# Pre-norm linear attention with a sign-weight layer on 8 cores: the front of the pipeline in another order, and TensorE's waits set ahead of the attention products

**Profiler page.** One profiled execution on the slowest core, in us unless ns is written; L12 is line 12 of the kernel. 1 busy time (PEld: TensorE's weight loads), 2 busy tenths in 40 slices (PEclk: granted clock), 3 DMA queues, 4 the chain that ended last, 5 costly groups with the idle time before them and its releaser, 6 DMA issues.

```text
span 667.9 us, 14027 instructions; the slowest of 8 cores (660.0 to 667.9 us)
## 1 busy us (share of the span) xinstructions
PE 629.9 (94%) x4634; PEld 307.3 (46%) x4634; DVE 471.9 (71%) x793; ACT 360.1 (54%) x602; POOL 60.9 (9%) x111
## 2 busy tenths in 40 slices
PE   3899898989989999999999999999999999999998
PEld 1335454444434444444444444444444444444443
DVE  4148877877748777777877777788777777876674
ACT  4337774866425565455556644555664455565321
POOL 7100000100000000000000000000000000000000
PEclk9999998989989999999999999999999999999999
DMA  9999998786796866767966676667686666644664
GB/s 185 181 185 189 165 184 126 136 156 154 133 143 119 162 152 153 168 136 118 165 162 153 145 174 126 154 133 170 146 151 166 136 147 145 122 119 109 168 135 157
DMA packets 179365, 100.59 MB, mean 151 GB/s; under 512 B 161760, under 2 KB 162016, under 8 KB 179296
## 3 DMA queue, kind: packets, MB, share of 16 engines
q1 hardware_dynamic: 161328, 43.60, 40.7%
q0 software_dynamic: 17968, 56.11, 33.5%
HBM read 53.81 MB, written 16.78 MB: 106 GB/s over the span
## 4 chain that ended last, share of the span: by engine, by line
PE 81%; DMA 9%; DVE 3%; issue 2%; SPq 2%; ACT 1%; POOL 1%; DVEq 0%; ACTq 0%; POOLq 0%
PE R L180 72%; DMA wv<-wvT 5%; DMA lnAT<-lnA 3%; PE R L246 3%; PE R L299 2%; PE R L272 1%; PE R L287 1%; SPq L1058 1%; PE R L223 1%; DMA kT<-phi 1%; PE R L290 1%; SPq L1056 1%; ACT qk L842 1%; DVE phi L635 1%; DMA xs<-x 1%
## 5 line engine op out<-in xcount | busy, mean ns | idle before, releaser
L180 PE MATMUL R<-wo,YT 128*128 128x512 bf16 x512 | 117.5, 383 | 0.3 <-ACT Asb L866 0.3
L180 PE MATMUL R<-wq,lnAT 128*128 128x512 bf16 x464 | 108.2, 388 | 5.0 <-DMA lnAT<-lnA 5.0
L821 ACT CAST qk<-R 128x512 bf16<-128x512 f32 x64 | 36.7, 589 | 137.6 <-PE R L180 132.1
L180 PE MATMUL R<-wv,lnAT 128*128 128x512 bf16 x464 | 104.9, 379 | 1.2 <-ACT qk L827 1.2
L180 PE MATMUL R<-wk,lnAT 128*128 128x512 bf16 x464 | 104.9, 379 | 0.3 <-ACT Asb L866 0.3
L180 PE MATMUL R<-wf,lnBT 128*128 128x512 bf16 x448 | 101.3, 379 | 0.0
L595 DVE TENSOR_TENSOR rot<-qk,tabS_s 128x2048 bf16<-128x2048 bf16 x32 | 39.2, 1226 | 75.0 <-ACT qk L827 74.6
L180 PEld LDWEIGHTS R<-wq,lnAT 128*128 128x128 bf16 x464 | 45.9, 100 | 62.1 <-issue 10.5
L180 PEld LDWEIGHTS R<-wo,YT 128*128 128x128 bf16 x512 | 48.7, 99 | 55.4 <-issue 2.9
L866 ACT CAST Asb<-R 128x512 bf16<-128x512 f32 x128 | 65.7, 599 | 15.2 <-PE R L246 15.0
L180 PEld LDWEIGHTS R<-wv,lnAT 128*128 128x128 bf16 x464 | 45.3, 98 | 55.9 <-issue 1.7
(11 more groups left out here) (76 smaller groups left out, 700.8 us busy)
## 6 DMA issues: line engine op xcount, KB each, us to landing
xs<-x POOLq DMA_DIRECT2D x30, 512.0 KB, 5.6
xr<-x POOLq DMA_DIRECT2D x29, 512.0 KB, 5.4
out<-xr POOLq DMA_DIRECT2D x28, 512.0 KB, 3.0
wq<-wqT POOLq DMA_DIRECT2D x4, 512.0 KB, 15.5
wk<-wkT POOLq DMA_DIRECT2D x4, 512.0 KB, 23.3
wv<-wvT POOLq DMA_DIRECT2D x4, 512.0 KB, 33.1
wo<-woT POOLq DMA_DIRECT2D x4, 512.0 KB, 44.3
wf<-wfT POOLq DMA_DIRECT2D x4, 512.0 KB, 26.6
```

Of the source, the lines that this page charges most:

```text
L180: m = pe.matmul(bank(b), lhs[:, k, :], w[:, k * D + half * 512:k * D + half * 512 + 512], start=(k == 0), stop=(k == 7))
L821: ac.copy(qk[c % 3][:, half * 512:half * 512 + 512], bank(b + half)).then_inc(a_q, 1)
```

**Old kernel.**

| what | value |
|---|---|
| time, median of 3 runs | 668.95 us (667.23 to 670.07) |
| profiled execution, its own time | 669.86 us |
| span of its slowest core (core 4); of all cores | 667.9 us; 660.0 to 667.9 us |
| TensorE matmul busy | 629.9 us (94%), 4634 instructions |
| VectorE, ScalarE busy | 471.9 us (71%), 360.1 us (54%) |
| TensorE on the chain that ended last | 81% |
| mean granted clock of cores 0 to 7 | 0.997, 0.987, 0.999, 0.990, 0.990, 0.995, 0.992, 0.997 |
| first TensorE instruction starts | 8.71 us |

**Task.**

```python
def block(x, Wq, Wk, Wv, Wo, weight):          # x: (8, 4096, 1024), one sequence per core
    h = layernorm(x)
    q, k, v = h @ Wq.T, h @ Wk.T, h @ Wv.T     # 16 heads of 64
    q, k = phi(rope(q)), phi(rope(k))          # phi(t) = elu(t) + 1
    # at each step t, for each head:
    #   K_sum += k_t ; KV += outer(k_t, v_t)
    #   y_t = (q_t @ KV) / max(q_t . K_sum, 1e-6)
    x = x + concat_heads(y) @ Wo.T
    return x + layernorm(x) @ sign(weight).T
```

**Modification.**

- The q and k projections of chunk 3 are made in banks 6 and 7, between the weight slices of the first three chunks; its v projection stays behind them. `ln_transpose(3)` moves ahead.
- For chunks 0 to 3 the rotary products, exponential and feature of q and of k are separate units of half the width (`unit`), all q ones first; the transposed q of chunks 0 and 1 and the transposed k are evicted by ScalarE alone, both banks in one instruction (`t_evict_all`).
- x of chunks 0 to 3 is loaded once, by SyncE, into the buffers `xr` that the residual uses; before, it was loaded into `xs` and once more into `xr`. The load of x of chunk 4 stands ahead of the last `wv` slice.
- 14 products of zeros (`KVs[0]`) run ahead of the first transposition, and 5 behind it; the first slice of `wq` goes to chunk 0 before chunk 1 is transposed. The buffer `zero` goes, and `from_state(0)` too, whose state is zero.
- The iterations start at chunk 6, with no sign layer in the first.
- In every iteration the waits of `update`, `scores` and `from_chunk` stand ahead of the second half of the v projection.

```diff
+V_FIRST = {2: 0, 0: 1, 1: 2}
+def qk_done(c, half=1):
+    return 2 * c + half + 1
+def v_rank(c):
+    return V_FIRST.get(c, c)
+def v_done(c, half=1):
+    return qk_done(v_rank(c), half)
+def unit(c, part):
+    return c + 4 * part if c < 4 else c + 4
...
+            def scores_ready(c):
+                if c < 2:
+                    pe.wait_ge(a_T, T_K[c] + 1)
+                else:
+                    pe.wait_ge(d_qT[c % 2], slotq(c))
+                    pe.wait_ge(d_kT[c % 2], slotq(c))
+            def update_ready(c):
+                if c > 0:
+                    pe.wait_ge(a_kvs, 3 * c)
+                    pe.wait_ge(v_clr, c)
+                pe.wait_ge(v_phi, unit(c, 1) + 1)
...
+            def warm_up(n):
+                for _ in range(n):
+                    pe.matmul(bank(3), KVs[0][:, 0:128], KVs[0][:, 0:512],
+                              start=True, stop=True, skip_group_check=True)
+            pe.wait_ge(v_init, 1)
+            warm_up(14)
+            pe.wait_ge(s_t["ident"], 16)
             ln_transpose(0)
+            warm_up(5)
+            first_slice(wq, "wq", 0, (0,), p_q)
             ln_transpose(1)
...
-            for a in (2, 3):
-                first_slice(wq, "wq", a, (0, 1, 2), p_q)
-            for a in range(WS):
+            first_slice(wq, "wq", 2, (0, 1, 2), p_q)
+            ln_transpose(3)
+            first_slice(wq, "wq", 3, (0, 1, 2), p_q)
+            pe.wait_ge(a_T, 4)
+            pe.wait_ge(v_T, 4)
+            proj_half(6, ln1T[3], wq, 0, p_q)
+            first_slice(wk, "wk", 0, (0, 1, 2), p_k)
+            proj_half(7, ln1T[3], wq, 1, p_q)
+            for a in (1, 2):
                 first_slice(wk, "wk", a, (0, 1, 2), p_k)
-            ln_transpose(3)
-            for a in (0, 1, 2):
+            pe.wait_ge(a_q, qk_done(3))
+            q_transpose(0)
+            first_slice(wk, "wk", 3, (0,), p_k)
+            q_transpose(1)
+            first_slice(wk, "wk", 3, (1, 2), p_k)
+            pe.wait_ge(a_T, T_Q[1] + 1)
+            proj_half(6, ln1T[3], wk, 0, p_k)
+            first_slice(wv, "wv", 0, (0, 1, 2), p_v)
+            proj_half(7, ln1T[3], wk, 1, p_k)
+            for a in (1, 2):
                 first_slice(wv, "wv", a, (0, 1, 2), p_v)
-            q_transpose(0)
-            first_slice(wv, "wv", 3, (0, 1, 2), p_v)
+            pe.wait_ge(a_k, qk_done(3))
             k_transpose(0)
+            first_slice(wv, "wv", 3, (2, 0), p_v)
+            k_transpose(1)
+            first_slice(wv, "wv", 3, (1,), p_v)
...
             for i in ITER:
...
-                for half in range(2):
-                    if i == I0:
-                        pe.wait_ge(v_y, 2 * (i - 2))
-                    else:
-                        pe.wait_ge(a_q, 2 * i + half + 1)
-                    proj_half(4 + half, ln1T[i % 4], wv, half, p_v)
+                if i == I0:
+                    pe.wait_ge(v_y, 2 * (i - 2))
+                else:
+                    pe.wait_ge(a_q, qk_done(i, 0))
+                proj_half(4, ln1T[i % 4], wv, 0, p_v)
+                pe.wait_ge(a_q, qk_done(i))
+                update_ready(i - 2)
+                scores_ready(i - 1)
+                pe.wait_ge(v_mask, i - 1)
+                pe.wait_ge(a_A, 4 * (i - 1))
+                if i > I0 + 1:
+                    pe.wait_ge(v_res2, 2 * (i - 7))
+                proj_half(5, ln1T[i % 4], wv, 1, p_v)
+                pe.wait_ge(a_k, qk_done(i))
                 update(i - 2)
-                pe.wait_ge(a_A, 4 * (i - 1))
-                pe.wait_ge(a_q, 2 * (i + 1))
-                pe.wait_ge(a_k, 2 * (i + 1))
-                if i > I0:
-                    pe.wait_ge(v_res2, 2 * (i - 7))
                 scores(i - 1)
-                pe.wait_ge(a_v, 2 * (i + 1))
+                pe.wait_ge(a_v, v_done(i))
                 from_state(i - 2)
                 from_chunk(i - 2)
...
@@ VectorE: its list for the first chunks
-            rope(0)
-            t_evict(3, ln1T[3])
-            feature(0)
-            rope_products(1)
-            t_evict(4, qT[0])
-            rope_parts(1)
...
+            t_evict(3, ln1T[3])
+            rope_products(0, 0)
+            rope_parts(0, 0)
+            rope_products(1, 0)
+            feature(0, 0)
+            rope_parts(1, 0)
+            rope_products(2, 0)
+            feature(1, 0)
+            rope_parts(2, 0)
+            rope_products(3, 0)
+            feature(2, 0)
+            rope_parts(3, 0)
+            rope_products(0, 1)
...
@@ ScalarE
+            def t_evict_all(n, dst):
+                ac.wait_ge(p_T, 2 * n + 2)
+                ac.copy(dst[:], R[:, 6 * 512:8 * 512]
+                        .rearrange("p (k t) -> p k t", t=128)).then_inc(a_T, 1)
...
@@ GpSimd
-            load_w(wq, wq_d, "wq", 0)
-            load_x(2)
-            load_w(wq, wq_d, "wq", 1)
...
+            for a in range(WS):
+                load_w(wq, wq_d, "wq", a)
+            for a in range(WS):
+                load_w(wk, wk_d, "wk", a)
+            for a in range(WS - 1):
                 load_w(wv, wv_d, "wv", a)
             load_x(4)
+            load_w(wv, wv_d, "wv", 3)
...
@@ SyncE
-            sy.dma_start(out=xs[0][:], in_=x_d[0:128, :]).then_inc(s_x0[0], 16)
-            sy.dma_start(out=xs[1][:], in_=x_d[128:256, :]).then_inc(s_x0[1], 16)
+            load_first(0)
             sy.dma_start(out=ident[:], in_=ident_d).then_inc(s_t["ident"], 16)
+            load_first(1)
+            load_first(2)
+            load_first(3)
...
-            sy.wait_ge(v_phi, 2)
+            transpose_q(2)
+            sy.wait_ge(v_phi, unit(0, 1) + 1)
             sy.dma_start(out=tabC[:, TE * 32:], in_=tabC_d[:, TE * 32:]).then_inc(s_t["tabC"], 16)
             sy.dma_start(out=tabS[:, TE * 64:], in_=tabS_d[:, TE * 64:]).then_inc(s_t["tabS"], 16)
```

More of the change, by code:

```diff
@@ L21 @@
 P0 = 3
-I0 = 7
+I0 = 6
 TE = 4
@@ L104, in build_program @@
         s_t = {n: sem(f"ld_{n}") for n in ("tabC0", "tabS0", "tabC", "tabS", "mask", "ident")}
-        s_x0 = [sem(f"ld_x0{i}") for i in range(2)]
+        s_x0 = [sem(f"ld_x0{i}") for i in range(NR)]
         s_x = [sem(f"ld_x{i}") for i in range(NX)]
@@ L218, in first_slice @@
                         elif name == "wk" and a == 0:
-                            pe.wait_ge(a_q, 2 * c + half + 1)
+                            pe.wait_ge(a_q, qk_done(c, half))
                         elif name == "wv" and a == 0:
-                            pe.wait_ge(a_k, 2 * c + half + 1)
+                            pe.wait_ge(a_k, qk_done(c, half))
                         for k in (2 * a, 2 * a + 1):
@@ L240, in scores @@
                     pe.wait_ge(d_kT[c % 2], slotq(c))
+            def scores(c):
                 for g in range(2):
@@ L300, in from_chunk @@
                                   va[:, h * 65:h * 65 + 65],
-                                  start=False, stop=(n in (6, 13)), skip_group_check=True)
+                                  start=(c == 0 and n in (0, 7)), stop=(n in (6, 13)),
+                                  skip_group_check=True)
                 m.then_inc(p_Y, 1)
@@ L343, in _ @@
-            for half in range(2):
[L344 to L348, removed]
+                pe.wait_ge(a_v, v_done(2, half))
                 proj_half(4 + half, ln1T[3], wv, half, p_v)
             ln_transpose(4)
-            pe.wait_ge(a_q, 8)
-            pe.wait_ge(a_k, 8)
+            scores_ready(0)
+            pe.wait_ge(a_v, v_done(1))
@@ L353, in _ @@
             scores(0)
-            k_transpose(1)
             pe.wait_ge(a_T, T_LN[4] + 1)
-            pe.wait_ge(v_T, T_LN[4] + 1)
+            pe.wait_ge(v_T, v_T_done(9))
             for half in range(2):
-                pe.wait_ge(a_v, half + 7)
+                pe.wait_ge(a_v, v_done(3, half))
                 proj_half(4 + half, ln1T[0], wq, half, p_q)
             zero_state()
-            for half in range(2):
-                pe.wait_ge(a_q, half + 9)
-                proj_half(4 + half, ln1T[0], wv, half, p_v)
+            pe.wait_ge(v_init, 2)
@@ L365, in _ @@
+            update_ready(0)
+            scores_ready(1)
             update(0)
@@ L403, in _ @@
             wo_proj(0, a_A, 13)
-            pe.wait_ge(d_1T[0], slot1(6))
             pe.wait_ge(v_y, 2 * (3))
             for half in range(2):
-                proj_half(4 + half, ln1T[2], wq, half, p_q)
-            update(3)
+                proj_half(4 + half, ln1T[1], wv, half, p_v)
+            update_ready(3)
+            scores_ready(4)
             pe.wait_ge(a_A, 16)
             pe.wait_ge(v_res1, 2)
+            update(3)
             scores(4)
-            pe.wait_ge(a_q, 14)
+            pe.wait_ge(a_v, v_done(5))
             from_state(3)
+            pe.wait_ge(v_mask, 4)
             from_chunk(3)
[L416 to L429, removed]
             for i in ITER:
@@ L472, in _ @@
             ffn(N - 7)
+            update_ready(N - 2)
+            scores_ready(N - 1)
```

(111 more changed lines are left out.)

275 lines of the change are left out of this document (120 added, 155 removed).

**After the run.** Run time went down by 1.6%.

The changed kernel takes 659.46 us (median of 4 runs, 656.99 to 660.01), the kernel before, timed beside it, 668.79 us: a ratio of 0.984, 95% interval 0.982 to 0.987. It is 9.3 us faster, where 15.3 us were forecast. (The ratio on record is not that of the two medians; 0.984 stands for 10.4 us of 668.8.) Two executions among those of the experiments, of 744 and 774 us, had one die at a lower granted clock and are left out of every median and ratio.

The account below looks back on a forecast made before the run. TensorE, busy for 94% of the span, was taken to bound the kernel; gains of 3 + 5 + 3 + 4.3 = 15.3 us off 669 gave 653.5 us, with 646 to 661 in 8 of 10 cases.

Parts of the forecast that it names:

- Iterations: Between update and scores, waits of 0.2 us, 24 times, 5.3 us together, hide ahead of a half projection; 4.3 us counted.
- Front: While weights arrive, chunk 3's q and k projections fill TensorE's 3.0 us of idle time on wk slices; 3 us counted.
- path to a slower kernel: Slices land 3 us later, ScalarE holds up TensorE, waits cost 0.1 us per iteration: about 674 us; over 0.5% slower 0.03.
- Zeros: At the start, products of zeros bring the clock up early, but TensorE then waited for a slice anyway; nothing counted.
- Middle: VectorE starts its features earlier, so late transposes and residual come earlier: 5 us of waits and 3 us of clock.
- 5 of waits: Middle: waits of 2.3, 2.0 and 2.4 us for late transposes and residual shrink; 5 of the 6.7 us counted.
- 3 of clock: Middle: lower clock behind each such wait, 16 products in 5.30 us instead of 3.62, 1.7 us each; 3 us counted.

**Why the prediction was right, and where its terms were off.**

The forecast of 653.5 us with a range of 646 to 661 held the measured 659.46 us, near its upper end; the forecast gain was 15.3 us, the measured one 9.3 us (ratio 0.984, 0.982 to 0.987).

**Main cause.** Two things make the kernel faster, and each was shown by taking it away. First, the semaphore waits of the iterations no longer stand between short products: with them put back the ratio rose by 0.0067, 4.5 us. Second, TensorE has fewer and shorter waits ahead of the seventh of the 31 state updates (`update`), which it reaches 7.9 us earlier (151.5 instead of 159.4 us in the mean of the cores). That second gain hangs on several parts together. With only the q and k projections and features of chunk 3 put back behind the weight slices, the seventh update came at 159.9 us and the ratio rose by 0.0088, 5.9 us; with only the order of the first x loads put back, it came at 159.2 us and the ratio rose by 0.0060, 4.0 us. Each of the two takes all of the 7.9 us away, so these losses can't be added up as shares of the gain. Each carries some 3 us of uncertainty. The half-width features, the evictions by ScalarE and the earlier start of the iterations were not tested alone.

**Iterations: forecast 4.3 us, measured 4.5 us.** The forecast was that the 24 gaps of 0.2 us between update and scores, 5.3 us, would close when the waits stand ahead of a half projection, and that a little would be lost again. The gaps closed, and came back 24 times, 5.4 us, when the waits were put back. That it is the length of the products which hides the waits (216 ns each in the projection, 28 ns in the update, 16 in 0.45 us) is inferred; what was tested is the place. This agrees with what the Trainium skill says in "TensorE: Matmul & The Clock Gate", Part 2, step 5 (NX overlap): the sequencer goes on to the next instruction as soon as it has committed one to the engine. So it can spend the time of a long product on waits. The stretch of 24 iterations shrank by 3.9 us in the mean of the cores: part went back to a wait of 1.5 to 2.4 us for transposed k ahead of the last update, on five cores, which the kernel before didn't have.

**Front: forecast 3 us, measured 1.2 us.** This is the term that was most mis-sized. The forecast was that chunk 3's q and k would fill 3.0 us of waiting for wk slices, and it took nothing off for the new order of the x loads. The first update starts 4.6 us earlier, of which 3.45 us is v of chunk 4, moved behind it; 1.2 us is left. The waits for slices did go: 2.0 us for wk in the mean of the cores (the 3.0 us were those of the slowest core) and 0.9 us for wv. But 2.3 us of waits for ScalarE came in their place on every core, for the evictions of transposed q (0.49 us), of transposed k (1.17) and of v (0.65). The forecast had this only in its path to a slower kernel and put it at nothing in its sum. And the loads did cost something: with four x chunks ahead, the first wq slice lands at 13.8 us instead of 12.2, and the products behind the third transposition begin at 22.1 us instead of 21.5 in the mean of the cores. Putting the old x order back doesn't help: it was 4 us slower, since VectorE now takes chunk 3's statistics before it evicts chunk 2, and TensorE waited 8.5 us for that. The kind of idle time was named rightly but not fully. With chunk 3 put behind, five of the eight cores waited for slices again, 2.5 us in the mean of all eight, and all waited 2.8 us for VectorE: the moved products pay by filling the waiting for weights and also by covering, and starting early, the work of the other engines.

**Zeros: forecast 0, measured none.** Without them the ratio was 0.983 (0.979 to 0.987). With them the first products of wq are at the higher clock (4 in 1.02 us instead of 1.86), but the first of the zeros waited for the identity until 5.8 us and the first 14 ended at 10.7 us, while the first normed chunk was ready at 8.6 us. This didn't hurt: without them TensorE only waited longer, 4.1 us, for VectorE. The Trainium skill ("TensorE: Matmul & The Clock Gate", Part 1) names two levels, 1.2 and 2.4 GHz, the lower one after idleness; the trace agrees, 427 and 216 ns per product of 512 columns. (The granted clock reads 1.00 in these first stretches, so there it is the time of a product that shows the level; behind the wait at 616 us it reads 0.72.)

**Middle: forecast 8 us (5 of waits, 3 of clock), measured 6.7 us in the mean of the cores** (7.9 us up to the seventh update less the 1.2). The forecast was that the waits of 2.3, 2.0 and 2.4 us go, with the lower clock behind each. Between the first and the seventh update TensorE was idle for 10.2 us before and 6.7 us after, 3.5 us less, and the same work took it 3.2 us less, as less of it ran at the lower clock: the clock was sized rightly, the waits were not. The waits for ScalarE and VectorE shrank from 7.6 to 2.4 us, but more waits for transposed k came: 4.2 us in the mean of the cores, where it was 1.4; on the slowest core 1.4 us at 80 us, 3.0 us at 102 us and 0.6 us at 115 us. They fit DMA engines that are full, which the profile shows at a share of 0.9 or more from 16 to 99 us. With k of chunk 2 issued 4.9 us earlier it landed only 0.6 us earlier, and later transposes took longer. With two wf slices held back the wait at 100 us went and those at 83 and 116 us grew. No run took that load away, so the cause is supported and not shown. Nor was it tested alone which part of the change removed the old waits.

**The slowest core: not in the forecast, 2.3 us, and mostly scatter.** In the two profiled executions the mean core gained 11.7 us, the slowest 9.4 us. The slowest core after has two long waits which the fastest doesn't have, for normed x at 222 us and for transposed k at 616 us, each of 2 us with a slow projection behind it; it loses about 7 us to the fastest behind the seventh update. Such waits fall on other cores and iterations in every kernel here. In its four executions the changed kernel had another slowest core each time, 3.7 to 6.2 us above the mean; in 23 of the kernel before it was 1.5 to 7.0 us above. So two executions can't show that the change widened the distance. Why a single transpose takes over 10 us in the middle of a steady run (12.3 us, landing at 221.6) is open.

The 6 us that are missing from the forecast are thus, by these two executions: 1.8 of the front, 1.3 of the middle, 0.4 of the iterations, and 2.3 between the mean and the slowest core. That the measured time still fell into the range owes to its width of 15 us: it lies 1.5 us from the upper end.

**What to carry to other kernels.**

Look for gaps that the profile puts down to "issue" between short instructions: a few semaphore waits cost 0.2 us there, and no such gap shows where they stand ahead of long products; over 24 iterations that was nearly half of this gain. Before counting a wait as removable, ask what lands next and which engine evicts next: here removed waits for weights returned as waits for ScalarE, and where the DMA engines were full an earlier issue hardly changed the landing. When products are moved into another stage, count what they cover on the other engines as well as on the one that they run on. And when parts of a change need each other, taking one away shows that it is needed, not how much of the gain it is.

**What was not expected of the hardware.**

- A transposing DMA issued 4.9 us earlier (67.2 instead of 72.1 us, mean of the cores), while the share of the DMA engines was above 0.9, landed only 0.6 us earlier. Such an instruction also occupied its queue for up to 11.07 us, where it takes 1.23 us otherwise.
- Nor did an earlier issue bring a load in earlier: the last wv slice was issued at 10.1 us instead of 14.3 and landed at 53.5 us instead of 51.3 (means of the cores). By then 9.8 MB had moved instead of 9.3, as x of chunk 4, 0.5 MB, now stands ahead of it. The order of the four x chunks is not what makes it late: with that order put back it landed at 54.0 us.
